# Two homes for tokens and convolution taps in VectorE's waits; q and k in three blocks with copies, v in the attention banks

## What was changed

The tokens and the convolved channels get two homes each, by the parity of the batch. The second home of the tokens lies in the part of `x2_all` that the early batches do not use yet, and that of the convolved channels in `w2`. `convolve` becomes `add_taps(b, c, some)`: VectorE adds some taps of the long part (c = 0) or the short part (c = 1) at a time, and `front` and `project` place these pieces. GpSimd adds none any more. TensorE also sums the short part of batch 2, now split around other work in batch 1. The second batch is loaded behind the first two front weights.

`project` makes three blocks: long q; short q and short k side by side; long k. ScalarE and VectorE copy the short halves to both halves of the partitions. v goes into the first two attention banks, between the second and the third block.

```diff
@@ SyncE
             load_x(0)
-            for dst, name in FRONT:
+            for dst, name in FRONT[0:2]:
+                load(dst, name, s_wf)
+            load_x(1)
+            for dst, name in FRONT[2:]:
                 load(dst, name, s_wf)
             for dst, name in ATTN:
                 load(dst, name, s_wa)
-            load_x(1)
+            load_x(2)
...
@@ GpSimd
             def front(b):
-                if b == 0:
-                    add_taps()
-
-            def add_taps():
...
+                pass
@@ ScalarE, project
                 act.wait_ge(qk_done, 2 * b + 1)
                 if b > 0:
                     act.wait_ge(s_done, NU * b)
-                nc.scalar.activation(by_half(qk[:, 0:2, :]), of_bank(ring[1]), ACT.Copy).then_inc(qk_copied, 1)
-                act.wait_ge(qk_done, 2 * b + 2)
-                if b == 0:
+                else:
                     act.wait_ge(s_wa, 16 * len(ATTN))
-                nc.scalar.activation(by_half(qk[:, 2:4, :]), of_bank(ring[0]), ACT.Copy, scale=kmask[:, 0:1]
-                                     ).then_inc(qk_copied, 1)
-                nc.scalar.activation(by_half(qk[:, 4:5, :]), of_bank(ring[0])[:, 0:1, :, :], ACT.Copy,
-                                     scale=kmask[:, 1:2]).then_inc(qk_copied, 1)
+                nc.scalar.activation(by_half(qk[:, 0, :]), ring[1][:, :, 0:2 * P], ACT.Copy).then_inc(qk_copied, 1)
+                for h in range(2):
+                    nc.scalar.activation(by_half(qk[rows_of(h), 3, :]), mixed[rows_of(1), :, :], ACT.Copy,
+                                         scale=kmask[rows_of(1), h:h + 1]).then_inc(qk_copied, 1)
                 act.wait_ge(v_done, b + 1)
...
+                nc.scalar.activation(va[:, :, :, 0:HD], v_bank[:, :, 0:D].rearrange("p t (h d) -> p t h d", d=HD),
                                      ACT.Copy).then_inc(v_copied, 1)
+                act.wait_ge(qk_done, 2 * b + 2)
+                for k in range(2):
+                    nc.scalar.activation(by_half(qk[:, 2 + 2 * k, :]), ring[0][:, :, 0:2 * P], ACT.Copy,
+                                         scale=kmask[:, k:k + 1]).then_inc(qk_copied, 1)
@@ VectorE
+            def add_taps(b, c, some):
+
+                home = xin[b % 2]
+                dst = conv[b % 2] if c == 0 else in_pairs(conv_s[b % 2])
+                if some[0] == 0:
+                    dve.wait_ge(s_x[b], 48)
+                    if b > 1:
+                        dve.wait_ge(pw_done, 2 * b - 2)
+                for tap in some:
+                    src = home[:, 0, tap:tap + S] if c == 0 else of_parity(home[:, 1, tap:tap + S], 0)
+                    w = wdw[:, c, tap:tap + 1]
+                    if tap == 0:
+                        ins = nc.vector.tensor_scalar(dst, src, w, vec2[:, 0, c:c + 1], ALU.mult, ALU.add)
+                    else:
+                        st.settle()
+                        ins = nc.vector.scalar_tensor_tensor(dst, src, w, dst, ALU.mult, ALU.add)
...
+            def copy_short(b):
+
+                dve.wait_ge(qk_copied, QK_COPIES * b + 1)
+                for h in range(2):
+                    V.tensor_copy(by_half(qk[rows_of(h), 1, :]), mixed[rows_of(0), :, :]).then_inc(short_copied, 1)
...
             def front(b):
+                if b == 0:
+                    add_taps(1, 0, range(0, 3))
+                if b == 2:
+                    add_taps(3, 0, range(3, 6))
                 pool(b)
                 if b == 0:
-                    convolve(1, (0,))
+                    add_taps(1, 0, range(3, TAPS))
+                    add_taps(2, 0, range(0, 1))
                 if b == 1:
                     sum_tiles(0)
-                    convolve(2)
                     dve.wait_ge(s_wa, 16 * len(ATTN))
+                    copy_short(0)
+                    add_taps(2, 0, range(1, 5))
                     count_keys(0)
+                    add_taps(2, 0, range(5, TAPS))
...
                     sums(b - 1, 1)
                     if b == 2:
-                        convolve(3)
+                        add_taps(3, 1, range(0, 4))
                     sums(b - 1, 2)
 
             def project(b):
                 if b > 0:
                     sum_tiles(b)
+                    copy_short(b)
+                    if b == 1:
+                        add_taps(3, 0, range(0, 3))
+                    if b == 2:
+                        add_taps(3, 0, range(6, TAPS))
+                        add_taps(3, 1, range(4, TAPS))
                     divide(b - 1)
                     count_keys(b)
@@ TensorE, project
...
+                pe.wait_ge(xt_copied, 2 * b + 1)
+                for h in range(2):
+                    for i in range(2):
+                        nc.tensor.matmul(ring[1][:, h, 2 * P * i:2 * P * i + 2 * P], wqk[:, 0, i, :],
+                                         xT_long[:, 2 * P * h:2 * P * h + 2 * P], start=(i == 0), stop=False)
+                pe.wait_ge(xt_copied, 2 * b + 2)
+                for i in range(2):
                     for h in range(2):
...
+                        last = nc.tensor.matmul(ring[1][:, h, 2 * P * i:2 * P * i + 2 * P], wqk[rows_of(h), 1, i, :],
+                                                xT_short[rows_of(h), :], start=False, stop=(i == 1))
+                last.then_inc(qk_done, 1)
+                if b == 0:
+                    pe.wait_ge(pool_done, 16)
+                else:
+                    pe.wait_ge(ot_copied, HG * b)
+                by_tile([v_bank[:, i, 0:D] for i in range(NT)], xT, wv, v_done)
+                for h in range(2):
+                    nc.tensor.matmul(ring[0][:, h, 0:2 * P], wqk[:, 0, 2, :], xT_long[:, 2 * P * h:2 * P * h + 2 * P],
+                                     start=True, stop=False)
...
                 if b > 0:
+                    pe.wait_ge(v_copied, b + 1)
                     turn_attended(b - 1)
@@ TensorE, start
             sum_taps(0)
             keep_clock(WARM_CONV)
+            pe.wait_ge(s_x[1], 48)
+            sum_taps(1, range(0, 2))
             pe.wait_ge(s_wf, 16 * len(FRONT))
             pointwise(0)
-            keep_clock(WARM_FOLD)
+            sum_taps(1, range(2, 4))
             transform(0)
-            pe.wait_ge(s_x, 96)
-            sum_taps(1)
-            pe.wait_ge(y_done, 1)
+            sum_taps(1, range(4, TAPS))
             keep_clock(8, misc)
             pointwise(1)
+            pe.wait_ge(s_x[2], 48)
+            sum_taps(2)
             pe.wait_ge(s_wa, 16 * len(ATTN))
             project(0)
             transform(1)
```

More of the change, by code:

```diff
@@ L138, in build @@
         ring4 = [r[:, :, :].rearrange("p a (b n) -> p (a b) n", b=2) for r in ring]
+        v_bank = upper[:, 0:2, :].rearrange("p a (b n) -> p (a b) n", b=2)
+        mixed = ring[1][:, :, 2 * P:]
         wdw = sb("wdw", [P, 2, TAPS])
@@ L146, in build @@
         beta = sb("beta", [P, D])
-        wqk = sb("wqk", [P, 2, 4, P])
+        wqk = sb("wqk", [P, 2, 3, P])
         kmask = sb("kmask", [P, 2])
@@ L180, in build @@
         at += 4 * N
+        tail_conv = w2[:, at:at + S + N]
+        at += S + N
         assert at <= E * HC * D
@@ L194, in rows_of, with by_half @@
             return slice(DL * h, DL * h + DL)
+        def by_half(ap):
+            return ap.rearrange("p (h n) -> p h n", h=2)
         w1b = sb("w1b", [P, E * HID // 2])
@@ L204, in build @@
         wide = sb("wide", [P, 2 * S])
-        conv = wide[:, 0:S]
-        conv_s = wide[:, S:S + N]
+        conv = [wide[:, 0:S], tail_conv[:, 0:S]]
+        conv_s = [wide[:, S:S + N], tail_conv[:, S:S + N]]
         pooled = sb("pooled", [P, 2, N // 2 + 1])
@@ L235, in build @@
         x2_all = sb("x2_all", [P, TT, D])
+        xin.append(x2_all[:].rearrange("p t d -> p (t d)")[:, TT * D - 2 * (S + 2 * HALO):]
+                   .rearrange("p (c n) -> p c n", c=2))
+        assert TT * D - 2 * (S + 2 * HALO) >= NT * D
         stats = sb("stats", [P, NT, 6])
@@ L332, in build @@
         sc_dram = dram("scores_linear", (B * N,))
-        s_x = sem("x_loaded")
+        s_x = [sem(f"x_loaded{b}") for b in range(B)]
         s_wc = sem("conv_weights_loaded")
@@ L357, in build @@
         qk_done, qk_copied, v_done = sem("qk_done"), sem("qk_copied"), sem("v_done")
+        short_copied = sem("short_qk_copied")
         v_copied = sem("v_copied")
@@ L470, in load_x @@
             def load_x(b):
[L471 to L474, removed]
+                if b > 1:
+                    sp.wait_ge(tap_sums_done, b - 1)
+                    sp.wait_ge(conv_done, 2 * (b - 1))
+                home = xin[b % 2]
+                sp.dma_start(home[:, 0, HALO:HALO + S], t["x"][b, 0:P, :]).then_inc(s_x[b], 16)
                 for h in range(2):
                     first = HALO - 2 * h
-                    sp.dma_start(xin[rows_of(h), 1, first:first + S], t["x"][b, P:D, :]).then_inc(s_x, 16)
+                    sp.dma_start(home[rows_of(h), 1, first:first + S], t["x"][b, P:D, :]).then_inc(s_x[b], 16)
```

(111 more changed lines are left out.)

25 lines of the change are left out of this document (11 added, 14 removed).

## What the kernel has to compute

```python
# convolution stage, per batch
h = depthwise_conv(x.T, w_dw, taps=7, padding='SAME') + b_dw
h = relu(w_pw @ h + b_pw)
h = max_over_pairs_of_tokens(h)                # 1024 -> 512 tokens
y = real(fft2(h.T))
h = (y - mean(y)) * rsqrt(var(y) + 1e-5) * gamma + beta

# attention: 12 heads of 16, feature map [1, x/2, x x^T/(4 sqrt 2)], causal
n = layernorm(h)
q, k, v = (heads(n @ W.T) for W in (Wq, Wk, Wv))
y = (phi(q) . cumsum(phi(k) v)) / (phi(q) . cumsum(phi(k)) + eps)
h = h + y @ Wo.T

# experts: 8 experts, the best one per token, then a tridiagonal feature
x = layernorm(h)
f = top_p * (gelu(x @ W1[e] + b1[e]) @ W2[e] + b2[e])
h = h + f + bk_scale * (clip(G(f @ Wv + bv) * top_k_mask(x @ Wm)) @ Wo + bo)
```

## Baseline

| what | value |
|---|---|
| time, median of 3 runs | 417.85 us (416.19 to 421.58) |
| the profiled execution's own time | 414.12 us |
| its span | 412.3 us |
| PE (TensorE) busy | 366.2 us, 89% |
| DVE (VectorE) busy | 278.0 us, 67% |
| ACT (ScalarE) busy | 147.3 us, 36% |
| POOL (GpSimd) busy | 107.2 us, 26% |
| the chain that ended last, by engine | PE 65%, DVE 21%, ACT 4%, DMA 4%, issue 3% |
| fused taps on VectorE (L793) | 36.0 us busy in 36 instructions |

### Profiler output for the unedited kernel

One profiled execution on the slowest core, in us unless ns is written; L12 is line 12 of the kernel. 1 busy time (PEld: TensorE's weight loads), 2 busy tenths in 40 slices (PEclk: granted clock), 3 DMA queues, 4 the chain that ended last, 5 costly groups with the idle time before them and its releaser, 6 DMA issues.

```text
span 412.3 us, 7861 instructions
## 1 busy us (share of the span) xinstructions
PE 366.2 (89%) x2744; PEld 262.1 (64%) x2745; DVE 278.0 (67%) x881; ACT 147.3 (36%) x291; POOL 107.2 (26%) x141
## 2 busy tenths in 40 slices
PE   7997799999989979999989987898899999997273
PEld 4483278447563655636764366797799888986251
DVE  6699998962589996893151896367456556556884
ACT  1001031973048521484435611643343334441000
POOL 2079100540016200162002324103443344422000
PEclk9999899999999999999977988879999999999555
DMA  8668301200000000004930002200411111113504
GB/s 259 234 193 309 102 2 34 70 4 2 0 2 2 1 2 0 2 2 172 350 102 29 2 14 98 81 2 32 166 49 54 45 45 49 51 45 57 173 2 153
DMA packets 21427, 30.77 MB, mean 75 GB/s; under 512 B 9732, under 2 KB 17860, under 8 KB 20884
## 3 DMA queue, kind: packets, MB, share of 16 engines
q1 hardware_dynamic: 17668, 24.22, 18.0%
q0 software_dynamic: 2208, 5.29, 4.4%
q10 hardware_dynamic: 1520, 0.86, 0.8%
HBM read 24.39 MB, written 5.96 MB: 74 GB/s over the span
## 4 chain that ended last, share of the span: by engine, by line
PE 65%; DVE 21%; ACT 4%; DMA 4%; issue 3%; DVEq 0%; POOL 0%; ACTq 0%; POOLq 0%
PE upper L1684 10%; PE ring L1670 6%; PE ring L1515 6%; PE upper L1533 5%; PE ring L1674 4%; DVE wide L793 3%; PE ring L1429 3%; PE upper L1590 2%; PE ring L1410 2%; PE upper L1359 2%; PE ring L1415 2%; PE upper L1515 2%; PE upper L1597 2%; PE ring L1435 2%; PE upper L1467 2%
## 5 line engine op out<-in xcount | busy, mean ns | idle before, releaser
L600 POOL TENSOR_SCALAR_AFFINE_SELECT probs<-probs 128x256 f32<-128x256 f32 (+1 forms) x54 | 28.2, 527 | 153.0 <-ACT probs L665 152.7
L744 ACT ACTIVATE probs<-ring,qk 128x128 f32<-128x128 f32 x138 | 38.2, 378 | 55.8 <-PE ring L1674 30.7
L1684 PE MATMUL upper<-w,probs 128*128 x276 | 51.7, 339 | 3.2 <-DVE probs L1157 1.8
L665 ACT ACTIVATE probs<-ring,ones 128x1024 f32<-128x1024 f32 (+1 forms) x45 | 43.9, 1014 | 19.4 <-PE ring L1515 19.3
L1684 PEld LDWEIGHTS upper<-w,probs 128*128 128x128 f32 x276 | 46.1, 196 | 5.3 <-issue 5.0
L1515 PE MATMUL ring<-qk 32*128 32x512 f32 (+3 forms) x276 | 43.3, 519 | 3.0 <-ACT probs L665 2.7
L616 POOL DMA_INDIRECT ffn_by_token<-probs,target x23 | 23.1, 1004 | 71.8 <-DVE probs L1165 64.6
L1670 PE MATMUL ring<-xsT,qk 128*128 128x128 f32 x276 | 37.0, 285 | 0.9 <-ACT xsT L736 0.9
L793 DVE SCALAR_TENSOR_TENSOR wide<-w,wdw,wide 128x1024 f32<-128x1024 f32 (+1 forms) x36 | 36.0, 1049 | 0.4
L1670 PEld LDWEIGHTS ring<-xsT,qk 128*128 128x128 f32 x276 | 34.1, 197 | 2.5 <-issue 1.3
L1515 PEld LDWEIGHTS ring<-qk 32*128 32x128 f32 x276 | 18.8, 194 | 24.7 <-ACT probs L665 14.4
(11 more groups left out here) (345 smaller groups left out, 665.1 us busy)
## 6 DMA issues: line engine op xcount, KB each, us to landing
w<-in_w SPq DMA_DIRECT2D x1, 4608.0 KB, 15.6
w1a<-in_w1a SPq DMA_DIRECT2D x1, 3072.0 KB, 10.5
w<-in_x SPq DMA_DIRECT2D x4, 512.0 KB, 3.7
w<-in_x SPq DMA_DIRECT2D x8, 256.0 KB, 4.8
w1b<-in_w1b SPq DMA_DIRECT2D x1, 1536.0 KB, 14.0
tokens<-x_all SPq DMA_DIRECT2D x4, 384.0 KB, 8.7
x_all<-ffn_by_token SPq DMA_DIRECT2D x4, 384.0 KB, 4.5
wide<-scores_linear SPq DMA_DIRECT2D x1, 1024.0 KB, 4.6
```

What stands on the lines that cost most here:

```text
L600: nc.gpsimd.affine_select(diag, diag, heads + [[1, P]], ALU.is_ge, minus_one, base=0, channel_multiplier=-1).then_inc(p_ready, 1)
L665: nc.scalar.activation(squares(b, n), score_bank(b, n)[:, :, 0:unit_width(n)], ACT.Square, bias=ones[:, 0:1], scale=0.25).then_inc(sq_done, 1)
L744: nc.scalar.activation(hT[slot][:, c, :], ring[slot][:, c % 2, P * (c // 2):P * (c // 2) + P], ACT.Gelu_apprx_tanh, bias=b1_col[slot][:, c ...
L1684: last = nc.tensor.matmul(att[2][:, 0:D], hT[slot][:, c, :], w2[:, bass.ds((e * HC + c) * D, D)], start=(c == 0), stop=(c == HC - 1))
```

## Forecast, written ahead of the run

Different engines hold the kernel in turn: VectorE up to the first projection, TensorE in all four projections. Gains 4.3 + 6 + 2.5 = 12.8 us, less 0.8, take 417.85 to about 406 us, range 401 to 413.

## On the chip

Run time went down by 4.4%.

The changed kernel takes 398.2 us (median of 4 executions, 396.35 to 399.2) beside 417.31 us for the kernel before in the same runs: a ratio of 0.9564, with an interval of 0.9517 to 0.9611, or 19.1 us. Ratios are taken over undisturbed executions; where few of those of the kernel before were left in one set of runs, the interval is wide, and the medians of all executions are given beside it. The profiled executions differ by less, 414.12 against 398.35 us, since the one of before was among its quicker ones: its 30 timed executions lie between 410.59 and 423.38 us.

What follows compares the result with a forecast made beforehand.

Steps and rivals of the forecast that it cites:

- GpSimd's taps hold up VectorE's small steps: First normalisation: five small steps take 1.19 instead of 0.16 us; about 5 us back, 4.3 us counted because TensorE limits.
- A q/k block less: All four projections, where TensorE is the chain: one of four q/k blocks dropped, 1.5 us each, 6 us in all.
- a convolution out of the second attention: VectorE's last convolution makes TensorE wait 2.47 us ahead of its transposes; dealt out into VectorE's waits, 2.5 us gained.
- 0.8 us off for the earlier taps and the copies: Deduction of 0.8 us for three taps ahead of the first pooling, which only just fit, and for the copies.
- The experts behind it are unchanged and only begin earlier: Experts behind the changed stages: claimed unchanged and only beginning earlier, with no gain of their own in the sum.

Runs made afterwards that it cites:

- the convolution part alone: The changed kernel with the four projection blocks, ScalarE's three copies and v behind them put back; ratio to before 0.9771, median 407.41 us.

## Afterwards

### Why the prediction was wrong in the time, with most of its terms right

The forecast was 406 us with a range of 401 to 413; the kernel takes 398.2 us, 19.1 us under before where 12 were forecast. The main cause of the gain is a shorter chain in the stages ahead of the experts: 13.4 us, most of it from VectorE's work leaving the path ahead of the first and the third projection and from a shorter projection. The rest, nearly 6 us, was not in the forecast. The forecast had these terms:

- **GpSimd's taps hold up VectorE's small steps; without them 5 us come back, and TensorE limits that to 4.3 us.** Right. VectorE's first normalisation went from 19.4 to 14.0 us, and the stretch up to the first projection from 27.1 to 22.4 us, 4.7 us. With six such additions put back on GpSimd alone, steps of 0.16 us took 1.1 us again and the stretch grew by 3.9 us. That fits what the Trainium skill says in "SBUF — State Buffer", section "SBUF: two separate sides": VectorE and GpSimd share a pair of ports as an exclusive lock, and a VectorE instruction with two inputs in SBUF and a GpSimd instruction that reads SBUF wait for each other, the second for the whole instruction of the first. The steps that were hit hardest are of that form. Here an added 128x512 tile took GpSimd 1.45 us (8.70 us for six), and a small step that met one took up to 1.0 us more.
- **A q/k block less gives 1.5 us in each of four projections, and a convolution out of the second attention 2.5 us.** Right within 0.2 us each: 1.3 us in three projections, and 3.9 us in the third, where both terms, 4.0 us, act together. What the forecast didn't say is that they depend on each other. The new projection lets v wait for the attention sums earlier than the old one let its transposes wait. With the new projection alone, ahead of the old convolution, TensorE stood idle for 7.80 us ahead of v and the kernel took as long as before (ratio 0.9996). With the convolution part alone it was 9.2 us faster.
- **0.8 us off for the earlier taps and the copies.** Wrong in sign, and small: the start became 0.7 us shorter, with 40 fewer matmuls on zeros in it and tap sums for the second batch in their place.
- **The experts behind it are unchanged and only begin earlier.** This is the step that failed. The last attention and the experts took 168.2 us in the trace before and 162.5 and 162.7 us in two traces after, with the same instructions. Most of the difference is TensorE's clock: a stretch of 13.8 us at a mean of 0.77 was 11.2 us at 1.00, one of 10.9 us at 0.94 was 9.4 us at 1.00, and eight matmuls on zeros at the end of the attention took 1.89 and then 1.05 us. A shorter wait for gathered tokens gave 0.8 us of it. The sum took every stage at the length it had in one trace, and took nothing for what the low clock adds to stages of either kernel, although the clock row of the page before falls to 7 and 8 tenths there.

The sum was also read from one trace, of an execution of 414.12 us, and taken off a median of 417.85 us. The two traced executions lie 15.8 us apart: 13.4 us of shorter chain and 5.7 us in the last attention and the experts, less 3.2 us that the first and the third attention took longer in the trace after, and 0.1 us at the end. The other 3.3 us of the 19.1 are there because the traced execution of before was quicker than the median. Where the slower ones lost their time no trace shows; their clocks point to the low clock, with a median of 0.922 for before (26 executions) and 0.938 after (8).

Why the clock falls less in the changed kernel was not settled. Filling waits that the change removes is not enough: zeros put into three of them left the kernel before at 418.3 us beside 418.25. Nor is leaving out zeros at the start: with 36 fewer of them it took 418.63 us, though that start then had low-clock stretches of its own. Nor is it only that the experts begin at another time: with GpSimd's additions put back they began 7 us later than in the changed kernel and still took 162.8 us together with the last attention. The Trainium skill, in "TensorE: Matmul & The Clock Gate", section "HAM oscillation — how this bites in real kernels", lays a fall to waits between groups of matmuls. Some rows agree (a wait of 3.73 us, then a projection at 0.79), and others show that such a wait isn't all of it. In the second trace of the changed kernel the second transform fell to 0.67 while TensorE was busy for 9.80 of 10.40 us; its only wait there and in the projection ahead lasted 0.60 us. And behind the same wait of 1.3 us, the same 16 matmuls, the gating product of the last batch, took 3.38 us in the kernel before and 1.95 us in the changed kernel.

### What to carry to other kernels

Before work is moved between engines, look for short instructions of one engine that take several times their usual length while another runs: the work that GpSimd took over from VectorE cost VectorE 5.4 us. Where one engine holds a result back, a new order that asks for it earlier gains nothing until that engine is relieved, so price such changes together. And a sum of stages should be made at full clock and the time at low clock stated as a term of its own, from several traces if there are any. Here the same code took 168.2 us in one kernel's trace and 162.5 us in the other's, and two executions of the kernel before lay up to 13 us apart.

### What the runs showed that was not expected

- A wait of TensorE was followed by a second cost: with GpSimd's additions put back, 3.73 us of waiting for the first normalisation by a projection of 14.0 us in place of 11.3; with the new projection alone, 7.80 us ahead of v by matmuls of 2.93 us in place of 1.57. But filling such waits with zeros did not bring the time back (418.3 beside 418.25 us).
- The last attention and the experts, the same code in all kernels, took 166.2 to 168.2 us in three traces with the old front and the old projection, and 162.5 to 162.8 us in three with the new ones. With one half new they took 163.5 us (the projection) and 164.3 us (the convolution), one trace each. The stretches that differ most are those with a granted clock under 1; what in the earlier stages would set it is open.
- The place of the low clock moves between two executions of one kernel: in the first and the third attention in one trace (1.6 us each), in the second transform in the other (3.1 us), with spans of 396.5 and 396.4 us.
